# Mixture-of-experts layer inside an eight-layer kernel: routing order in the attention step, six-deep expert rings, the shared expert moved among the expert pairs, a queue drain left out

## The edit

The router's norm moves to the head of VectorE's step, and the logit copy from the step's end to behind the split of the maxima; the four pieces of the first half's slot search run one step earlier. The ring of gathered rows has six places in place of four, the ring of weights six in place of eight. The shared expert's four quads leave their stretch: each is dealt over four consecutive turns of the pair loop, six turns a quad, from turn 2 on. GpSimd signals the end of phase 2 without a drain.

```diff
--- before.py
+++ after.py
@@ -560,14 +560,14 @@
         row_stats(dve, m, b, s("x_stats_ready"))
 
     for k in range(-8, B + (4 if L.routed else 2)):
+        if L.routed:
+            within(k - 3, route_norm, (k - 3) % 2, dve, m, s)
         L.of_batch(k + 1, first_pass, 0)
         L.of_batch(k - 2, residual)
         if L.shared_kv:
             if k == -6:
                 weights_sums(dve, m, s)
             within(k + 5, combine_stats, dve, m, s)
-        if L.routed:
-            within(k - 3, route_norm, (k - 3) % 2, dve, m, s)
         if L.rope:
             L.of_batch(k + 6, norm)
             L.of_pair(k + 5, roped, "k")
@@ -578,6 +578,8 @@
             L.of_batch(k + 1, first_pass, 2)
             L.of_batch(k + 1, first_pass, 3)
         L.of_batch(k + 1, max_pieces)
+        if L.routed:
+            within(k - 3, route_take_logits, dve, m, s)
         if L.rope:
             L.of_pair(k + 3, scaled, "k")
             L.of_pair(k + 4, variances, "q")
@@ -588,11 +590,10 @@
         if L.routed:
             L.of_batch(k + 6, input_stats)
             L.of_batch(k + 5, norm)
-            within(k - 3, route_take_logits, dve, m, s)
             within(k - 4, route_weights, (k - 4) % 2, dve, m, s)
             within(k - 3, route_pick, (k - 3) % 2, dve, m, s)
-            if B - 2 <= k < B + 2:
-                first_slots(dve, m, s, range(2 * (k - B + 2), 2 * (k - B + 3)))
+            if B - 3 <= k < B + 1:
+                first_slots(dve, m, s, range(2 * (k - B + 3), 2 * (k - B + 4)))
         if L.shared_kv:
             L.of_batch(k + 5, norm)
 
@@ -1433,7 +1434,7 @@
 
 
 PAIR = 2 * CAP
-ROW_RING, W_RING, OUT_RING, GATHER_RING = 4, 8, 4, 3
+ROW_RING, W_RING, OUT_RING, GATHER_RING = 6, 6, 4, 3
 ROW = D + 2 * E
 TOKENS = B * T
 KEYED = float(2 * TOKENS)
@@ -1586,51 +1587,46 @@
 
 
 
-def shared_vector(dve, nc, m, s):
...
-def shared_scalar(act, nc, m, s):
...
-def shared_tensor(pe, nc, m, s):
...
+SHARED_FIRST, SHARED_STEPS = 2, 6
+
+
+def shared_step(p, stage, f, *args):
+
+    q, at = divmod(p - SHARED_FIRST, SHARED_STEPS)
+    if 0 <= q < QUADS and at == stage:
+        f(q, *args)
+
+
+def shared_products(q, pe, m, s):
+    rhs = m.xnT_all[:, 4 * q:4 * q + 4, :].rearrange("d b t -> d (b t)")
+    ge(pe, s("sh_added"), q)
+    pe.matmul(m.pX[0][0:F, 1, :], m.sh_in[:, 0:F], rhs, start=True, stop=True)
+    pe.matmul(m.pX[1][0:F, 1, :], m.sh_in[:, F:2 * F], rhs, start=True, stop=True).then_inc(s("sh_product"), 1)
+
+
+def shared_silu(q, act, m, s):
+    act.wait_ge(s("sh_product"), q + 1)
+    act.activation(m.sh_gate[q % 2][:, :], m.pX[0][0:F, 1, :], ACT.Silu).then_inc(s("sh_silu"), 1)
+
+
+def shared_hidden(q, dve, m, s):
+    dve.wait_ge(s("sh_silu"), q + 1)
+    dve.tensor_tensor(m.sh_hidden[q % 2][:, :], m.sh_gate[q % 2][:, :], m.pX[1][0:F, 1, :], ALU.mult)\
+       .then_inc(s("sh_hidden"), 1)
+
+
+def shared_output(q, pe, m, s):
+    pe.wait_ge(s("sh_hidden"), q + 1)
+    for i in range(4):
+        t = pe.matmul(m.pX[0][:, 1, D * i:D * i + D], m.sh_hidden[q % 2][:, T * i:T * i + T], m.sh_out[:, :],
+                      start=True, stop=True)
+    t.then_inc(s("sh_output"), 1)
+
+
+def shared_add(q, dve, m, s):
+    dve.wait_ge(s("sh_output"), q + 1)
+    xq = m.x[:, 4 * q:4 * q + 4, :].rearrange("t b d -> t (b d)")
+    dve.tensor_tensor(xq, xq, m.pX[0][:, 1, :], ALU.add).then_inc(s("sh_added"), 1)
 
 
 
@@ -1673,8 +1669,8 @@
         pool.wait_ge(s(f"r_stored{j}"), 16 * (B // 2))
     pool.wait_ge(s("tables_filled"), 2 * 16)
     pool.wait_ge(s("e_halves"), 3)
-    for p in range(-3, PAIRS):
-        in_pairs(p + 3, gather)
+    for p in range(1 - ROW_RING, PAIRS):
+        in_pairs(p + ROW_RING - 1, gather)
         in_pairs(p, scatter)
 
 
@@ -1713,6 +1709,8 @@
         in_pairs(p, hidden)
         in_pairs(p + 1, first)
         in_pairs(p, second)
+        shared_step(p, 0, shared_products, pe, m, s)
+        shared_step(p, 2, shared_output, pe, m, s)
 
 
 def experts_scalar(act, nc, m, s):
@@ -1735,6 +1733,7 @@
         in_pairs(p + 2, rows)
         in_pairs(p, hidden)
         in_pairs(p + 1, gate)
+        shared_step(p, 1, shared_silu, act, m, s)
 
 
 def experts_vector(dve, nc, m, s):
@@ -1759,6 +1758,8 @@
     for p in range(-1, PAIRS):
         in_pairs(p + 1, hidden)
         in_pairs(p, scale)
+        shared_step(p, 1, shared_hidden, dve, m, s)
+        shared_step(p, 3, shared_add, dve, m, s)
 
 
 
@@ -1773,7 +1774,8 @@
 
 
 def combine_total(b, pool, m, s):
-    pool.wait_ge(s(f"loaded{b % GATHER_RING}"), 16 * (PAIRS // W_RING + b // GATHER_RING + 1))
+    weights = len(range(b % GATHER_RING, PAIRS, W_RING))
+    pool.wait_ge(s(f"loaded{b % GATHER_RING}"), 16 * (weights + b // GATHER_RING + 1))
     g = m.gathered[:, b % GATHER_RING, :, :]
     for n in (4, 2, 1):
         pool.tensor_tensor(g[:, 0:n, :], g[:, 0:n, :], g[:, n:2 * n, :], ALU.add)
@@ -2109,7 +2111,8 @@
                     pool.tensor_scalar(table[:, side, :], table[:, side, :], m.norm_w[:, 2 * c + side:2 * c + side + 1],
                                        None, ALU.mult)
             experts_gpsimd(pool, nc, m, s)
-            phase_end(pool, s, 2)
+            pool.sem_inc(s("phases_ended"), 1)
+            pool.wait_ge(s("phases_ended"), 4 * 2)
             attention_gpsimd(pool, nc, m, s, L1)
             phase_end(pool, s, 3)
             ffn_gpsimd(pool, nc, m, s, F1)
@@ -2139,7 +2142,6 @@
             dve.wait_ge(s("inputs_ready"), 1)
             dve.tensor_copy(m.wk_spread[:, :].rearrange("c (h d) -> c h d", d=DH),
                             m.wkv[L1][:, 0:DH].unsqueeze(1).to_broadcast([D, H, DH]))
-            shared_vector(dve, nc, m, s)
             experts_vector(dve, nc, m, s)
             phase_end(dve, s, 2)
             attention_vector(dve, nc, m, s, L1)
@@ -2177,7 +2179,6 @@
             attention_scalar(act, nc, m, s, L0)
             phase_end(act, s, 1)
             act.wait_ge(s("inputs_ready"), 1)
-            shared_scalar(act, nc, m, s)
             experts_scalar(act, nc, m, s)
             phase_end(act, s, 2)
             attention_scalar(act, nc, m, s, L1)
@@ -2202,7 +2203,7 @@
             attention_tensor(pe, nc, m, s, L0)
             phase_end(pe, s, 1)
             pe.wait_ge(s("inputs_ready"), 1)
-            shared_tensor(pe, nc, m, s)
+            slots_tensor(pe, m, s)
             experts_tensor(pe, nc, m, s)
             phase_end(pe, s, 2)
             attention_tensor(pe, nc, m, s, L1)
```

## The computation

```python
x = x + xattn(_layernorm(x), ctx, ...)            # L0: causal, 16 heads of 8
x = x + moe(_layernorm(x), ...)                   # L0: 64 experts, top 8, 64 slots an expert

def moe(x, router_w, w_gate, w_up, w_down, ws_gate_up, ws_down):   # x: all 2048 tokens
    logits = x @ router_w.T
    topk_w, topk_ids = top_k(softmax(logits), 8); topk_w /= topk_w.sum(-1)
    ...                                            # tokens to (expert, slot), at most 64 an expert
    h = silu(xb @ w_gate) * (xb @ w_up)            # xb: 64 experts x 64 slots x 128
    y = h @ w_down
    routed = segment_sum(y[slot] * topk_w, token)
    gu = x @ ws_gate_up                            # the shared expert, every token
    shared = (silu(gu[:, :96]) * gu[:, 96:]) @ ws_down
    return routed + shared
```

## Where the time went without the edit

| what | us |
|---|---|
| time, median of three | 1392.91 |
| time of the profiled execution | 1383.41 |
| its span | 1381.7 |
| its busy time: PE, DVE, ACT, POOL | 906.4, 774.1, 399.6, 389.7 |
| first gather of the experts issued | 305.17 |
| first row transpose of the experts on PE | 316.44 |
| last scaling of a pair starts | 442.99 |
| first transfer of the summing behind it | 450.49 |

### Its profile

One profiled execution on the slowest core, in us unless ns is written; L12 is line 12 of the kernel. 1 busy time (PEld: TensorE's weight loads), 2 busy tenths in 40 slices (PEclk: granted clock), 3 DMA queues, 4 the chain that ended last, 5 costly groups with the idle time before them and its releaser, 6 DMA issues.

```text
span 1381.7 us, 29022 instructions
## 1 busy us (share of the span) xinstructions
PE 906.4 (66%) x10959; PEld 643.3 (47%) x10959; DVE 774.1 (56%) x2322; ACT 399.6 (29%) x885; POOL 389.7 (28%) x421
## 2 busy tenths in 40 slices
PE   3876776345444399999995457888665787582313
PEld 1555555223222267777774235777523766430001
DVE  2667675563222335544432773788667278758564
ACT  1333332111111023322310661434265533151000
POOL 2222221013454612551002417777001033300000
PEclk9889786555555569999966555899956555596555
DMA  6900000003441411101000000000000000000001
GB/s 185 347 28 13 9 14 9 13 19 95 125 129 52 151 33 33 33 3 63 3 2 1 0 1 1 2 3 3 2 0 1 1 1 0 0 1 0 0 0 31
DMA packets 37149, 48.62 MB, mean 35 GB/s; under 512 B 5494, under 2 KB 27096, under 8 KB 37020
## 3 DMA queue, kind: packets, MB, share of 16 engines
q1 hardware_dynamic: 33162, 40.25, 9.4%
q0 software_dynamic: 2560, 6.30, 1.5%
q10 hardware_dynamic: 1298, 0.32, 0.1%
HBM read 33.22 MB, written 13.63 MB: 34 GB/s over the span
## 4 chain that ended last, share of the span: by engine, by line
PE 42%; DVE 29%; issue 9%; DVEq 7%; ACT 4%; DMA 4%; POOLq 3%; POOL 2%; ACTq 0%; PEldq 0%; PEld 0%; SPq 0%
PE pX L256 9%; PE pO L329 8%; DVE mx L529 4%; PE pS L241 4%; DMA region<-token_rows,e_token 3%; PE pS L1229 2%; DVE region L1262 2%; DVE region L1260 2%; PE pX L275 1%; DVE amax L803 1%; PE pO L949 1%; PE pS L1078 1%; PE pS L230 1%; DVE bn L602 1%; DVE rden L547 1%
## 5 line engine op out<-in xcount | busy, mean ns | idle before, releaser
L529 DVE TENSOR_REDUCE mx<-pS 128x8 f32<-128x1024 f32 (+1 forms) x128 | 139.4, 1089 | 163.9 <-PE pS L241 99.8
L610 POOL TENSOR_TENSOR rstd<-var,minus_half 128x1 f32<-128x1 f32 (+1 forms) x96 | 54.3, 567 | 371.9 <-DVE var L606 310.8
L427 ACT ACTIVATE probs<-pX 128x1024 f32<-128x1024 f32 x96 | 98.3, 1024 | 133.8 <-PE pX L275 133.6
L256 PE MATMUL pX<-qT,region 32*64 32x128 f32 (+1 forms) x1024 | 94.4, 315 | 6.6 <-ACT probs L427 6.6
L246 PE MATMUL pS<-keys,qT 32*128 32x128 f32 x1024 | 94.4, 335 | 0.0
L256 PE MATMUL pX<-qT,keys 32*128 32x128 f32 x1024 | 91.8, 329 | 3.8 <-ACT probs L427 3.6
L256 PEld LDWEIGHTS pX<-qT,keys 32*128 32x128 f32 x1024 | 77.6, 226 | 27.3 <-issue 23.8
L246 PEld LDWEIGHTS pS<-keys,qT 32*128 32x128 f32 x1024 | 79.7, 232 | 2.6 <-issue 2.5
L256 PEld LDWEIGHTS pX<-qT,region 32*64 32x64 f32 (+1 forms) x1024 | 66.2, 181 | 30.2 <-issue 28.0
L241 PE MATMUL pS<-region,qT 32*128 32x192 f32 x512 | 75.8, 399 | 5.9 <-DVE mx L529 5.5
L547 DVE RECIPROCAL rden<-pO 128x128 f32<-128x128 f32 x48 | 45.9, 957 | 59.5 <-PE pO L329 59.3
(11 more groups left out here) (383 smaller groups left out, 2254.7 us busy)
## 6 DMA issues: line engine op xcount, KB each, us to landing
region<-experts_dram SPq DMA_DIRECT2D x32, 320.0 KB, 3.1
token_results<-zeros SPq DMA_DIRECT2D x1, 8192.0 KB
region<-token_results SPq DMA_DIRECT2D x16, 512.0 KB, 3.3
token_rows<-region SPq DMA_DIRECT2D x16, 128.0 KB, 1.7
process_w<-processT_dram SPq DMA_DIRECT2D x1, 2048.0 KB
out_dram<-x SPq DMA_DIRECT2D x1, 1024.0 KB, 5.1
x<-x_dram SPq DMA_DIRECT2D x1, 768.0 KB, 8.6
ctxT<-ctxT_dram SPq DMA_DIRECT2D x1, 768.0 KB, 10.5
```

What stands on the lines that cost most here:

```text
L256: pe.matmul(out, k, m.qT[at, p % 2, b % 2, :], start=j == 0, stop=False)
L427: act.activation(out, m.pE[:, :, :], ACT.Exp, scale=scale).then_inc(L.sem("exp_done"), 1)
L529: dve.tensor_reduce(out, src, AX.X, ALU.max).then_inc(L.sem("maxed"), 1)
L610: pool.tensor_tensor(m.rstd[:, b, :], m.var[:, b, :], m.minus_half[:, 0:1], ALU.pow).then_inc(ready, 1)
```

## Timing with the edit

The kernel now needs 5.3% less time.

The changed kernel took 1314.53 us (median of four, 1311.38 to 1322.71) against 1390.49 us before in the same comparison: ratio 0.9471, 95% interval 0.9391 to 0.9552 (the ratio is the comparison's own figure, not the quotient of the two medians). The prediction was 1329 us, with 1306 to 1354 as its range.

The account below looks back on a forecast made before the run. It took a VectorE-TensorE chain to pace attention and a ring with nothing busy to pace the expert pairs. Savings of 18 + 47 + 3 = 68 us gave 1325, put at 1329 us for losses, range 1306 to 1354.

Parts of the forecast that it names:

- The expert term: Expert pair loop: six row places bring 4.1 us a pair near GpSimd's 2.66, last scaling 47 us earlier, shared expert's stretch included.
- The attention term: Attention steps: second pass no longer behind the router's norm, logit copy in an idle gap; some 1.3 us a step, 18 together.
- The drain term: End of phase 2: the drain waits 6.50 us, the scatters must still land, so 3 us were counted as saved.
- The prediction's way to a time that is not faster: Gathers landing in over 6 us instead of 3.2, VectorE waiting for logits: about 1390 us; within 1% 0.04, slower 0.01.

## Afterwards

### Why the prediction was right, and where its terms were off

**The main cause: the ring of gathered rows.** The kernel got faster by 5.3%, and the larger part of that (3.3% with the rings alone) is there because more pairs of experts are in flight. TensorE takes up the rows of a pair two turns ahead, so a gather that lands lets the pair two before it be finished; the scaling of that pair frees a ring place, and the next gather goes out. The prediction read 8.3 us for this round and said that the look-ahead left only two of four places working, so that six places would bring the loop down to the 2.66 us in which GpSimd issues one gather and one scatter. They did. From the first gather to the last scaling the experts took 137.8 us before and 89.4 after. With the rings alone put into the kernel before, that stretch took 91.9 us and the time fell to 0.9672 of before (0.9587 to 0.9757). With the row ring alone put back to four in the changed kernel it took 131.9 us, and the scatters waited 56.0 us for scalings in place of 10.0. With five places a pair took 2.90 us, near a third of the round, and with four 3.96, near half of it.

**The clock was not the cause.** TensorE's granted clock in the stretch rose from 0.52 to 0.72, which looks like an explanation. The kernel with the rings alone had 0.60 and kept the gain; the one with four places had 0.63 and lost it. What ended TensorE's waits before was the DMA of the gathered rows, not its own speed (300 to 452 us; waited for, us in total, times, longest us):

```profile
PE pM L1685 <- DMA region<-token_rows,e_token: 61.3, 25, 4.2
```

After the change these waits came to 18.9 us in all.

**The expert term: 47 counted, 48.5 measured.** The prediction counted from a first gather at 305 us and put the last scaling at 396 in place of 443. From the first gather to the last scaling 48.5 us are gone (137.8 to 89.4). The term was right, but the shared expert has little part in it: its own stretch was 12 us long, yet four gathers went out while it ran (305.17 to 309.36), and first gather to last scaling was only 2.5 us longer with the rings alone (91.9) than with the whole change (89.4). Two other kernels with the same expert code (the third row buffer, the drain put back) had 89.6 and 91.0, so even these 2.5 us are partly scatter.

**The attention term: 18 counted, 6.6 in the pair of traces.** The prediction saw rightly that TensorE's second pass stood behind the router's norm, and after the change the second pass starts right behind the maximum. What it missed is what the norm writes: one of two row buffers, from which the rows of two batches earlier are still being stored. Behind the maximum and the residual the norm came 3.2 us after that store was issued (166.27 to 169.51 in one step) and found it landed; at the head it comes 1.8 us after (163.63 to 165.41), the store takes 1.7, and VectorE stood idle for it 4.7 us in eight steps. With a third buffer this wait was gone and the first gather came at 288.7 us, 16.5 before that of the kernel before, near the 18 counted. More than the idle time itself came back (9.9 us against 4.7).

Part of this may lie with TensorE's granted clock, which differs between the traces from 64 to 223 us: 0.84 in the kernel before, 0.78 in the changed one, 0.82 with the third buffer. In the traces where it was 0.77 the first gather came at 309.4 us with the old order (the rings alone) and at 299.1 and 300.2 with the new one (four and five row places), so between equal clocks the order moved it by 9 to 10 us and not by 6.6. Why the clock differed no run shows, and what the store and the clock each cost was not separated. On the average of two profiles with the old order and four with the new one the first gather moved by 8.8 us. By time the order's worth stays open: with the old order put back the ratio was 0.9733 (0.9665 to 0.9802) against 0.9471 for the whole change, on another chip, and the kernel with the third buffer, at 0.9577 (0.9451 to 0.9704), was not shown to be faster than the changed one.

**The drain term: 3 counted, -1.4 measured.** The prediction took the part of the 6.50 us drain in which the scatters had landed as saved. The first transfer behind the phase did start 3.2 us after the last scaling ended (388.3) in place of 7.1 us (443.4). But GpSimd has another drain, behind its first addition of the token sums, and that one then took 5.4 us of idle time. With the drain put back, the first token sum started 13.6 us behind the last scaling, without it 15.0. The three profiles with the drain had 13.6 to 13.9 us, the five without it 15.0. In these kernels the first drain behind the scatters is paid at either place: it ended 5.3 us after GpSimd's last scatter instruction (445.10 to 450.41 in the kernel before), and where it stood one transfer and one addition later, 5.4 us after that addition. Why it takes this long no run here shows.

**The other side.** The prediction's way to a time that is not faster was a gather's landing stretched to over 6 us by more traffic. The median landing during the pairs went from 2.8 us before (320 to 440 us) to 3.7 (300 to 385 us), with the DMA share of the stretch up from 0.34 to 0.53. That lengthens the round by about 0.9 us, an estimate of 9.2 us in all; shared by four pairs in flight, 2.3 us each, it stays under GpSimd's pace of 2.66. The Trainium skill ("DMA: Bandwidth & Descriptors", section "Anatomy of one DMA — SWDGE (gpsimd) path") gives a DMA from GpSimd about 2.0 us plus its bytes at 436 GB/s. For the 128 KB of a gather that is an estimate of 2.3 us; the trace's 2.8 and 3.7 us lie above it. Here scattered rows were gathered, with weight loads beside them; what makes the difference no run shows. For the 64 KB of a scatter at the end of the phase, with little else moving, the trace's 2.2 us agrees with the estimate of 2.15.

**Sum.** 48.5 + 6.6 - 1.3 makes 53.8 us of the 60.7 between the profiled spans; the other 6.9 lie in code that the change does not touch, whose length varied by 14 us between profiles. The prediction's 68 us, cut to 64 for losses, met a median difference of 76 us and an interval of 62 to 85. Of these 76 us the stretches that the change touches account for 54; 7 lie in the untouched code, and 15 more between the medians and the profiled executions, of which the changed kernel's (1322.71 us) was the slowest of its four. The mechanism in the experts was right; that the total came so near was partly luck, because scatter made up for the two terms that were too large.

### What to carry to other kernels

In a ring like this one the turns that share one round are its places less the turns that the consumer looks ahead. Read the look-ahead in the order of the engine that consumes the buffers, divide the round by the turns that share it, and compare the quotient with the issue time of the engine that refills: the larger sets the pace. An operation that is moved earlier in a step must be checked for what it overwrites as well as for what it reads, a store that is still under way above all. Leaving a drain out behind DMAs saved nothing here, because another drain of the same engine followed before the work that mattered.

### What was not expected of the hardware

GpSimd's first drain behind its scatters ended 5.3 us after the last scatter instruction where it stood right behind it (three kernels), and where it stood one transfer and one addition later it still left 5.4 us idle behind that addition (five kernels). The untouched rest of the kernel (some 920 us) varied from 917 to 931 us between profiles of different kernels with the same code there, so that whole times separate differences under about 1% poorly where the marks of one stretch separate 2 us.
